# Norm weights loaded ahead of the gate matrix, and VectorE's norm factors made ahead of its first scan

### What is the reference?

```python
# x (32, 128, 512), ctx_512 (32, 128, 128), w_out (512, 512), gate_w, up_w (2048, 512), down_w (512, 2048)
def _L0_xattn_ref(q, k, v, q_norm_w, k_norm_w, w_out):
    q = _rms_norm(q, q_norm_w)
    k = _rms_norm(k, k_norm_w)
    # heads split; v from the context as it is
    q = q * cos + _rotate_half(q) * sin
    k = k * cos + _rotate_half(k) * sin
    scores = jnp.einsum('bgnqd,bgkd->bgnqk', qg, k) * scale
    scores = jnp.where(causal, scores, jnp.asarray(-1e+30, scores.dtype))
    attn = jax.nn.softmax(scores, axis=-1)
    out = jnp.einsum('bgnqk,bgkd->bgnqd', attn, v)
    return out @ w_out.T

def _mx_dequant(t):      # for the three weight matrices and their inputs, in blocks of 32
    max_abs = jnp.max(jnp.abs(blocks), axis=-1)
    scales = jnp.maximum(max_abs / _FP8_MAX, _EPS)
    q = (blocks / scales[..., None]).astype(jnp.float8_e4m3fn).astype(jnp.float32)
    return (q * scales[..., None]).reshape(rows, feat)

def _L0_ffn_ref(x, gate_w, up_w, down_w):
    gate = _mx_linear(x2d, gate_w)
    up = _mx_linear(x2d, up_w)
    h = jax.nn.silu(gate) * up
    out = _mx_linear(h, down_w)

x = x + _L0_xattn_ref(_layernorm(x), ctx_512, ctx_512, q_norm_w, k_norm_w, w_out)
x = x + _L0_ffn_ref(_layernorm(x), gate_w, up_w, down_w)
```

### What does the change do?

The two loads of norm weights are issued before the first quarter of the gate matrix instead of behind it, and VectorE makes the norm factors before its wait for that quarter instead of before its wait for the second. Nothing else differs.

```diff
@@ -532,11 +532,11 @@
-            load_gate(0)
             sp.dma_start(norm_b[:, 0:NH, :].rearrange("p h d -> p (h d)"),
                          q_norm_w.rearrange("(a n) -> a n", a=1).broadcast_to([P, C])).then_inc(norm_in, 16)
             sp.dma_start(norm_b[:, NH:NQK, :].rearrange("p h d -> p (h d)"),
                          k_norm_w.rearrange("(a n) -> a n", a=1).broadcast_to([P, CK])).then_inc(norm_in, 16)
+            load_gate(0)
             for dst, src in ((cos_sb, rope_cos), (sin_sb, rope_sin)):
                 sp.dma_start(dst[:], src).then_inc(angles_in, 16)
             for q in range(1, 4):
@@ -1227,7 +1227,7 @@
                 v.sem_inc(tab_fac, 1)
 
             for q in range(4):
-                if q == 1:
+                if q == 0:
                     norm_scales()
                 v.wait_ge(gate_in[q], 16)
                 look_at(0, q)
```

### What did one profiled run look like?

How to read it: one execution, slowest core, us unless ns; L and a number is a source line. 1 busy time by engine, 2 the same in 40 slices (tenths; PEclk the granted TensorE clock), 3 DMA queues, 4 the chain that set the end, 5 groups by cost and what they waited for, 6 DMA issues and landing times.

```text
span 1356.2 us, 26045 instructions
## 1 busy us (share of the span) xinstructions
PE 1225.8 (90%) x7296; PEld 602.6 (44%) x7296; DVE 1111.4 (82%) x2203; ACT 757.2 (56%) x1585; POOL 1038.9 (77%) x966
## 2 busy tenths in 40 slices
PE   0454549999999999999999999999999999999997
PEld 0233324444444444444444444444444444444442
DVE  7999778888888888888888888888888888876553
ACT  1667774565665666555555555556556556543221
POOL 3878996887888888887888888888888878765552
PEclk9975769999999999999999999999999999999998
DMA  9845744667666566655566566655666666663222
GB/s 315 308 112 131 170 94 90 122 129 139 132 134 129 128 127 128 134 128 129 130 136 129 127 124 134 129 127 129 137 133 133 130 116 133 128 127 79 62 55 55
DMA packets 467286, 177.40 MB, mean 131 GB/s; under 512 B 431904, under 2 KB 436384, under 8 KB 466208
## 3 DMA queue, kind: packets, MB, share of 16 engines
q1 hardware_dynamic: 467232, 176.77, 58.9%
HBM read 55.05 MB, written 16.78 MB: 53 GB/s over the span
## 4 chain that ended last, share of the span: by engine, by line
PE 67%; DVE 11%; POOL 9%; issue 7%; ACT 3%; DMA 2%; POOLq 0%; DVEq 0%; ACTq 0%; SPq 0%
PE bk_acc L646 6%; PE bk_gate L646 6%; PE bk_up L648 6%; PE bk_up L646 6%; PE bk_gate L647 6%; PE bk_up L647 6%; PE bk_gate L648 6%; PE bk_acc L648 6%; PE bk_acc L647 6%; DVE area L1138 2%; PE bk_row L646 2%; PE bk_row L647 2%; PE bk_row L648 2%; PE bk_s L618 2%; POOL area L843 2%
## 5 line engine op out<-in xcount | busy, mean ns | idle before, releaser
L708 ACT ACTIVATE bk_ht<-area 128x512 f32<-128x512 f32 x128 | 77.0, 602 | 291.6 <-POOL area L858 291.6
L848 POOL TENSOR_TENSOR area<-area 128x512 f16<-128x512 f32 x128 | 148.1, 1157 | 100.1 <-ACT area L737 100.1
L843 POOL TENSOR_TENSOR area<-area 128x512 f32<-128x512 f32 x128 | 135.6, 1059 | 110.4 <-DVE area L999 110.3
L646 PE MATMUL bk_acc<-down_t,area 128*128 128x512 f16 x512 | 195.0, 381 | 6.7 <-DMA area<-area 6.7
L646 PE MATMUL bk_gate<-gate_t,area 128*128 128x512 f16 x512 | 194.6, 380 | 1.6 <-DMA area<-area 0.9
L647 PE MATMUL bk_acc<-down_t,area 128*128 128x512 f16 x512 | 194.8, 380 | 0.0
L648 PE MATMUL bk_acc<-down_t,area 128*128 128x512 f16 x512 | 194.8, 380 | 0.0
L647 PE MATMUL bk_gate<-gate_t,area 128*128 128x512 f16 x512 | 194.6, 380 | 0.0
L648 PE MATMUL bk_gate<-gate_t,area 128*128 128x512 f16 x512 | 194.5, 380 | 0.0
L646 PE MATMUL bk_up<-up_t,area 128*128 128x512 f16 x512 | 194.0, 379 | 0.0
L647 PE MATMUL bk_up<-up_t,area 128*128 128x512 f16 x512 | 194.0, 379 | 0.0
(11 more groups left out here) (187 smaller groups left out, 2759.1 us busy)
## 6 DMA issues: line engine op xcount, KB each, us to landing
area<-in_x_dram SPq DMA_DIRECT2D x64, 256.0 KB, 3.0
area<-area SPq DMA_TRANSPOSE x576, 3.1
x_scratch<-area SPq DMA_DIRECT2D x32, 256.0 KB, 2.2
area<-x_scratch SPq DMA_DIRECT2D x32, 256.0 KB, 3.0
out_dram<-area SPq DMA_DIRECT2D x32, 256.0 KB, 2.2
gate_t<-in_L_ffn_gate_w_dram SPq DMA_DIRECT2D x4, 1024.0 KB, 9.5
up_t<-in_L_ffn_up_w_dram SPq DMA_DIRECT2D x1, 4096.0 KB, 19.2
down_t<-in_L_ffn_down_w_dram SPq DMA_DIRECT2D x1, 4096.0 KB, 21.1
```

Of the source, the lines that this page charges most:

```text
L646: pe.matmul(dst, lhs_hi, rhs_hi, start=start, stop=False)
L843: nc.gpsimd.tensor_tensor(blocks(hd), blocks(yq[(c - 1) % 2]), spread(hm[(c - 1) % 2], NB), ALU.mult).then_inc(hd_ready, 1)
L848: nc.gpsimd.tensor_tensor(hdp[:, 1, :], hd, hdp[:, 0, :], ALU.subtract).then_inc(hlo_ready, 1)
```

### What were the times without the change?

| | |
|---|---|
| time, median of 3 (lowest to highest) | 1357.17 us (1357.1 to 1358.72) |
| the profiled execution's own time, and its span | 1357.95 us, 1356.2 us |
| busy share of the span: PE, DVE, ACT, POOL | 90%, 82%, 56%, 77% |
| chain of waits by engine | PE 67%, DVE 11%, POOL 9%, issue 7%, ACT 3%, DMA 2% |
| SP's issue of the first gate quarter; q norm weights; k norm weights | 0.74 us; 1.26 us; 1.80 us from the span's start |
| their time from issue to landing | 5.2; 5.4; 7.0 us |
| `up_w` for the scan: issue, time to landing, first use | 25.90, 19.2, 48.10 us |

### What was expected?

PE works on tiles nearly all the span, but VectorE's waits bound the setup; of 4.0 us moved, the context's load lets 0.6 through: 1357.17 - 0.6 gives 1356.6 us, between 1354.9 and 1358.4.

### What happened to the run time?

New time over old: 1.0015, so close to no change.

| | before | after |
|---|---|---|
| time, median of 22 runs each (lowest to highest) | 1356.82 us (1354.25 to 1358.89) | 1358.82 us (1355.47 to 1361.18) |
| ratio to before, 95% interval | | 1.0015 (1.0008 to 1.0021), that is 1.1 to 2.8 us slower |
| span of the profiled execution | 1356.2 us | 1357.5 us |

What follows compares the result with a forecast made beforehand.

Steps and rivals of the forecast that it cites:

- What bounds it there: First 30 us of setup: VectorE's chain of waits counts, idling 4.87 us until the first gate quarter lands, then scans back to back.
- The landing of the first quarter: Setup loads: two norm-load issues, about 1.0 us, ahead of the first gate quarter make it land at about 7.0, not 5.98.
- The landing of the norm weights: Setup loads: norm weights issued first should land by 4 to 5 us, letting the factors be done by 7 to 9.
- The price of the factors: VectorE between first and second quarter: norm factors take 4.0 us, 9.48 to 13.48; moved, they run while the first quarter travels.
- The limits behind it: After the first quarter: second quarter lands at 12.0, context at 28.8, so only 0.6 us of the 4.0 moved is gained.
- The cap at the context: Scan of the whole context: load issued at 14.23 lands at 28.8; scan began at 29.44, so can come only 0.6 us earlier.
- From the peak to the end: After the context's scan: later loads have slack of about 3 us, so 0.6 us should reach the tiles.
- The prediction's way to a slower time: Setup: norm rows land only at 7.0, factors' 4.0 us precede all quarters, scans end at 25.0, kernel 1358.2 us; slower 0.05.

### Why was the prediction wrong?

The main cause: VectorE's chain through the four quarters of the gate matrix sets when the rest begins, and the two norm loads, put ahead of the first quarter, made it usable at 9.47 us instead of 5.98. That delay of 3.49 us and 1.11 us of new waits on GpSimd ate the 4.00 us that taking the norm factors out of the chain brought. The gate matrix's peak, the last result of this chain, came 0.60 us late (24.60 against 24.00), a second meeting with GpSimd at 62 us made it 1.39, and the kernel took 1358.82 instead of 1356.82 us. With the loads' order alone changed, the kernel took 1361.65 us beside 1356.75 of the kernel before, its peak 3.61 us late; with VectorE's order alone, 1360.60 beside 1355.93 us, 3.82 us late. With GpSimd's rope tables cut to one head, the changed kernel's peak stood at 24.01 and the time was that of before (1356.21 beside 1355.93 us).

Point by point:

- **What bounds it there.** The prediction put VectorE's chain on the path of the setup, first behind the landing of the first gate quarter. That was right: the two kernels with half of the change each moved the peak by 3.6 and 3.8 us and the time by 0.35% and 0.29%.
- **The landing of the first quarter: the step that failed.** The change was to cost it the 1.0 us of two more issues ahead of it, which gave 7.0 us. It came at 9.47. The issue was priced well, at 1.67 instead of 0.74 us; what the prediction put at nothing was the time from issue to landing, which grew from 5.2 to 7.8 us. An issue of 0.4 us says little of how long a transfer holds back the one behind it. The profile of the kernel before had a sign of it: there the q norm weights landed at 6.66, the k norm weights, 64 KB, only at 8.80, and from 6 to 8 us the DMA moved 46 and 95 GB/s. That slow stretch was harmless behind the first quarter, and the change put it ahead. With 128 different rows of the same sizes, from other tensors, read instead, the quarter was usable at 7.96: 1.51 of the 3.49 us come of what is read, most likely of the one row read 128 times, and 1.98 of the two loads as such, 0.93 of these being the later issue. With the norm loads in another queue, the quarter took 7.9 us and landed at 8.6, and the norm weights at 9.2, so it isn't a matter of the order in one queue.
- **The landing of the norm weights.** Forecast at 4 to 5 us, measured at 6.69. It cost nothing by itself: the factors were done at 8.9, ahead of the quarter.
- **The price of the factors.** The 4.0 us were read from a stretch in which GpSimd made the rope tables. By themselves they take 2.2 us. Two operations on 2 columns made the difference: 1.46 us before and 0.17 after, and 0.49 before and 0.17 after. I took the 4.0 us for work; 1.6 us of it was waiting, and such waiting moved to whatever VectorE did next beside GpSimd. Two block scalings of 0.20 us took 0.99 and 0.52. With GpSimd's tables cut to one head, the first took 0.20 and the peak came at 24.01.
- **The limits behind it.** The second quarter's landing at 12.0 and the context's at 28.8 were to cap the gain at 0.6 us. Neither bound the changed kernel. The second quarter landed at 12.3 (issued at 3.46, 8.8 us to landing), near the forecast, but VectorE came to it only at 13.77; the context's scan began at 30.04 with no idle time before it. The cap at the context was not as fixed as the prediction had it, since its load moves with the queue: with 128 different rows the load was issued at 13.69 instead of 14.23, and the scan began at 28.54, 0.90 us early and without a wait.
- **From the peak to the end.** The prediction carried a shift through unchanged. It did not stay so: an operation on one column at 62 us took 1.03 instead of 0.23 us, since it came just behind the start of a GpSimd instruction, and the delay went from 0.60 to 1.39 us. With VectorE 0.57 us late in the kernel before and no load moved, the same operation took 0.83 us and the delay became 1.16. It meets a kernel that is early as well: with 128 different rows the chain was 0.90 us early and this operation took 0.91 us, which left 0.22. None of these values is kept to the end. Near 192 us the changed kernel was 0.98 us late, the one with the delay alone 0.42 us late, and the one with 128 different rows 0.97 us early again.
- **The other side.** The prediction's way to a slower time, norm rows that land late, gave 25.0 us for the peak and 1358.2 us. The peak was at 24.60; the way was other, as the loss stood at the quarter and not at the norm weights, and the range ended at 1358.4, 0.4 us short.

What stays open is how the delay in the setup reaches the end. VectorE is 1.39 us late at 62 us and 1.33 us late at its last instruction, the profiled span is 1.3 us longer, and the medians differ by 2.0 us with an interval of 1.1 to 2.8. These agree, but that the first three are so close may be chance: the kernel with GpSimd's tables cut to one head was 0.47 us late at 62 us, and its last VectorE instruction came 1.25 us early, in one trace each, while the executions of the kernel before alone spread from 1354.25 to 1358.89 us. With VectorE 0.57 us late, 1.16 at 62 us, and no load moved, the time lay between 1.2 us less and 1.5 us more, so that a delay of this size was not shown to cost time by itself. That the chain's delay sets the time is shown by the two halves of the change; for the change's own 2.0 us it is argued from the same chain. Why the norm loads are slower to land than 128 different rows was not tried further.

### What carries over to other kernels?

Two small loads put ahead of a large one cost it more than their issue here: 3.5 us, of which 0.9 were the issue. Such a price can be read beforehand from when the small loads landed and from how many GB/s moved around them. When an operation looks far too long for its size, look at the other engine beside it first: moving it away does not win that wait, if the next operation takes its place. A shift of half a microsecond in this tightly woven setup did not stay half a microsecond: it grew at one instruction and shrank again further on. Gains and losses of the size of one such collision (here 0.8 us) can't be carried to the end by adding, and one late instruction in one trace doesn't give them either.

### What did the runs show of the hardware?

- Two loads that put one row of 2 KB and one of 512 B into all 128 partitions were usable 6.69 us after the span's start; with 128 different rows of the same sizes, read from other tensors, 3.85 us. From 4 to 5 us the DMA moved 28 GB/s in the first case and 262 in the second, with the gate quarter issued behind them at 1.67 in both.
- A VectorE `tensor_scalar` of float32 on 128x64 took 0.20 us with GpSimd idle and 0.99 with a GpSimd `tensor_tensor` beside it; a `tensor_tensor` on one column near 62 us took 0.23 to 1.03 us. Each time, where GpSimd ran beside it, it ended within 0.05 us of GpSimd's instruction. Reductions and reciprocals beside GpSimd did not change: the scans of the gate matrix took 2.29 us throughout, and the reciprocals behind them 0.55. Nor did a `tensor_scalar` on one column: 0.15 us with GpSimd running and with GpSimd idle.
- The first gate quarter, 1 MB, took 5.2 us from issue to landing with nothing ahead of it, 7.8 us with the two norm loads ahead of it in one queue, and 7.9 us with them in ScalarE's queue at the same time.
